# The block-scale reciprocals of six weight groups: GpSimd's power in place of VectorE's reciprocal

## The chip, the cores and the metric

The kernel runs on all 8 cores of one Trainium2 chip, one image and its text per core, with no exchange between the cores. The time is the device time of the slowest core in microseconds (us), the median of several runs. TensorE is written PE, its weight loads PEld, VectorE DVE, ScalarE ACT, GpSimd POOL, SyncE SP (here it only issues DMAs).

## The reference

Per image: 36 patches and a class row are embedded to rows of 256, put ahead of 512 text rows (549 rows in all), then one attention block with 16 heads and one feed-forward block whose inputs and weights are rounded to FP4 in blocks of 16. The part that the change touches is the rounding of the weights:

```
def fp4_quant_dequant(x):
    xb = x.reshape(shape[:-1] + (shape[-1] // BLOCK, BLOCK))
    scale = jnp.max(jnp.abs(xb), axis=-1, keepdims=True) / 6.0
    scale = jnp.maximum(scale, jnp.float32(1e-12))
    xn = xb / scale
    idx = jnp.searchsorted(_MID, jnp.abs(xn))
    q = _GRID[idx] * jnp.sign(xn) * scale
...
gate = fp4_linear(x, w_gate)
y = fp4_linear(x, w_up)
return fp4_linear(jax.nn.silu(gate) * y, w_down)
```

The three weights have 704 x 256 elements each.

## The kernel before

The 549 rows lie in five tiles (128, 128, 128, 128 and 37 rows for the projection; 101, 128, 128, 128 and 64 for the feed-forward part). The 16 heads are taken in five groups, 73 units of scores in all; for each unit PE forms the scores in PSUM (`score`), DVE takes the negated row maximum (`max`, L1286), ACT takes the exponential (`exp`, L852), and PE weighs the queries with them (`weigh`, L1117). PSUM has three slots for scores, so the three engines work a few units apart.

All engines' orders are written out by hand in one list, SCHEDULE. Each engine walks through the list and issues the steps that it has a handler for, in that order, each behind its own semaphore waits. An engine never overtakes its own waiting step.

The three weights are loaded as six groups of 128 x 704 elements (r = 0 to 5; groups 0 to 3 for gate and up, 4 and 5 for down). In each group a partition has 44 blocks of 16. Per group the steps are: `w_max` (DVE, L1205, the largest magnitude per block), `w_scale` (DVE, L1210 and L1212: two instructions on 128 x 44, the scale and a slightly smaller copy to be inverted), `w_inverse` (L1216: DVE's reciprocal of that copy, 128 x 44, in place), `w_norm` (L435, values times the inverse; on DVE as `w_norm_d` in groups 0, 1 and 4, on POOL in 2, 3 and 5), `w_abs` (ACT, L917), `w_floor` (DVE, L1221, where the group has it), `w_add` (L727 on POOL, L1225 on DVE), `w_take` (L731 or L1229), `w_quant` (L443), and then PE's transposes `turn_w`. The steps of a group are chained by one semaphore, w_done[r]. This work is spread through the attention part. The same DVE reciprocal serves the feed-forward inputs (`x_inverse`, `h_inverse`), which stay as they are.

POOL already takes powers: the inverse deviation of the layer norms (`a_rstd`, `c_rstd`, L685) is var_eps to the power of minus one half, one element per partition, the exponent coming from a constant tile `minus_half`.

In SCHEDULE the six `w_inverse` steps stand among POOL's steps as follows:

```
a_rstd.2 low.0 [w_inverse.0] rest.1 w_add.0 low.1 w_take.0 w_quant.0 [w_inverse.1] rest.3 w_quant.1
scale_q.0.0 a_rstd.4 scale_q.0.1 [w_inverse.2] w_norm.2 [w_inverse.3] low.4 w_norm.3 w_add.2 scale_q.1.0
w_take.2 w_quant.2 [w_inverse.4] w_add.3 scale_q.1.1 w_take.3 [w_inverse.5] w_norm.5 w_quant.3 w_add.4
residual.0 w_take.4 w_quant.4 scale_q.2.0 c_rstd.0
```

Of the kernel before, what the change touches and what calls it, by code (L numbers as in the profile page):

```python
# [8 lines left out]
ALU = mybir.AluOpType  # L9
# [6 lines left out]
P = 128  # L16
# [34 lines left out]
Q_MAX, Q_FLOOR, Q_SCALE, Q_INVERSE, Q_SCALED, Q_STEPS, Q_SUMMED, Q_ROUNDED, Q_DONE = range(1, 10)  # L51
# [79 lines left out]
def fusion_program(nc, patches, txt, tok_wt, tok_b, tok_cls, tok_pos, wkvq_in, bkvq_in, temp_map, w_rows, down_rows,  # L131
# [20 lines left out]
    DH = 16  # L152
    QUADS = len(HEAD_GROUPS)
    QH = max(n for _, n in HEAD_GROUPS)
    QR = QH * DH
    CH = T // P
    TAIL = T - CH * P
    PIECES = CH + 1
    heads = [n for _, n in HEAD_GROUPS]
    first_row = [h * DH for h, _ in HEAD_GROUPS]  # L160
    HALF = (T + 1) // 2
# [41 lines left out]
    NB = GROUP // BLOCK  # L203
# [8 lines left out]
    for word in SCHEDULE.split():  # L212
        step, _, bank_no = word.partition(">")
        name, *args = step.split(".")
        args = tuple(int(x) for x in args)
        words.append((name, args))
        if name == "warm":
            bank_at[name, args] = (int(bank_no), fills[int(bank_no)])
            assert int(bank_no) >= RING or not scored[int(bank_no) // 2]
            continue  # L220
        if name == "score":
            scored[args[0] % SLOTS] += 1
        if name == "first_bias":
            name, args = ("proj_k", "proj_v", "proj_q")[args[0]], (0,)
        if bank_no:
            b = int(bank_no)
            bank_at[name, args] = (b, fills[b])
            if (name, args) == ("proj_k", (LATE,)):

                bank_at["proj_v", args] = bank_at["proj_q", args] = (b, fills[b])  # L230
            if b < RING:
                if scored[b // 2]:
                    late.add((b, fills[b]))
                else:
                    early[b] += 1
            fills[b] += 1
# [15 lines left out]
    with ExitStack() as ctx:  # L252
        def sb(name, shape, dt=F32):
            return ctx.enter_context(nc.sbuf_tensor(name, shape, dt))

        def sem(name):
            return ctx.enter_context(nc.semaphore(name))
# [9 lines left out]
        def unit_scores(g):  # L267
# [5 lines left out]
        ones3 = sb("ones3", [P, P], BF16)  # L273
        part_of = sb("part_of", [3, 2])
        minus_half = sb("minus_half", [P, 1])
        zero = sb("zero", [P, 1])
        primed = sb("primed", [P, 1])
        hall = sb("h_rows", [P, TILES, D])
# [64 lines left out]
        const_set, ident_set, zero_set, exp_primed = (  # L343
            sem(n) for n in ("const_set", "ident_set", "zero_set", "exp_primed"))
# [39 lines left out]
        def floored(stage, k):  # L384


            return int((stage + "_floor", (k,)) in words)
# [4 lines left out]
        def rounded(stage, k):  # L392
            return Q_ROUNDED + floored(stage, k)

        def w_of(r):
            return Quantiser(raw[:, r * GROUP:(r + 1) * GROUP], n_home[:, r % 2, :], e_home[:, r % 2, :],
                             w_small[:, r, 0, :], w_small[:, r, 1, :], w_small[:, r, 2, :], w_done[r],
                             floored("w", r))
# [32 lines left out]
        def spread_scale(eng, q):  # L431

            eng.wait_ge(q.done, Q_INVERSE)
            m, n = q.amax.shape
            eng.tensor_tensor(blocks(q.scaled), blocks(q.values), spread(q.inverse, m, n), ALU.mult)\  # L435
                .then_inc(q.done, 1)


        def scale_back(eng, q):

            eng.wait_ge(q.done, Q_ROUNDED + q.floored)
            m, n = q.amax.shape
            eng.tensor_tensor(blocks(q.values), blocks(q.steps), spread(q.scale, m, n), ALU.mult).then_inc(q.done, 1)  # L443

        def w_norm(eng, r):

            if r >= 2:
                eng.wait_ge(w_done[r - 2], rounded("w", r - 2))
            spread_scale(eng, w_of(r))
# [23 lines left out]
        def residual(eng, k):  # L473
            m = feed[k].rows
            eng.wait_ge(attn_at[k], transfers(m))
            eng.wait_ge(feed_in[k], transfers(m) if k != LATE else 16)
            eng.tensor_tensor(hall[0:m, k, :], hall[0:m, k, :], attn[0:m, k % 2, :], ALU.add).then_inc(h2_done[k], 1)
# [168 lines left out]
        def _(pool):  # L646
# [16 lines left out]
            pool.wait_ge(const_set, 8)  # L663
            pool.memset(ones3[0:3, :], 1.0).then_inc(const_set, 1)
            pool.wait_ge(const_set, 9)

            def clear_first():

                pool.memset(x_home[:, 0:k0_cols + heads[0] * HALF], 0.0).then_inc(first_cleared, 1)
# [17 lines left out]
            def scale_q(qi, part):  # L687
# [34 lines left out]
                            .then_inc(qs_done, 1)  # L722
                pool.wait_ge(qs_done, scaled_before[qi + 1])

            def add_steps(q):
                pool.wait_ge(q.done, Q_STEPS + q.floored)
                pool.tensor_tensor(q.scaled, q.scaled, q.steps, ALU.add).then_inc(q.done, 1)  # L727

            def take_steps(q):
                pool.wait_ge(q.done, Q_SUMMED + q.floored)  # L730
                pool.tensor_tensor(q.steps, q.scaled, q.steps, ALU.subtract).then_inc(q.done, 1)  # L731
# [3 lines left out]
                 "a_rstd": lambda k: inverse_deviation(norm_of(0, k)),  # L735
                 "c_rstd": lambda k: inverse_deviation(norm_of(1, k)),
                 "scale_q": scale_q, "residual": lambda k: residual(pool, k),
                 "w_norm": lambda r: w_norm(pool, r), "w_add": lambda r: add_steps(w_of(r)),
                 "w_take": lambda r: take_steps(w_of(r)), "w_quant": lambda r: scale_back(pool, w_of(r)),
                 "x_norm": lambda k: spread_scale(pool, x_of(k)), "x_add": lambda k: add_steps(x_of(k)),  # L740
                 "x_take": lambda k: take_steps(x_of(k)), "x_quant": lambda k: scale_back(pool, x_of(k)),
                 "h_norm": lambda k: h_norm(pool, k), "h_add": lambda k: add_steps(h_of(k)),
                 "h_take": lambda k: take_steps(h_of(k)), "h_quant": lambda k: scale_back(pool, h_of(k))})

# [440 lines left out]
        def _(dve):  # L1185
# [21 lines left out]
            def block_scale(q):  # L1207

                dve.wait_ge(q.done, Q_MAX)
                dve.tensor_scalar(q.inverse, q.amax, SIXTH * SHRINK, TINY * SHRINK, ALU.mult, ALU.max)\  # L1210
                    .then_inc(q.done, 1)
                dve.tensor_scalar(q.scale, q.amax, SIXTH, TINY, ALU.mult, ALU.max).then_inc(q.done, 1)  # L1212

            def block_inverse(q):
                dve.wait_ge(q.done, Q_SCALE)
                dve.reciprocal(q.inverse, q.inverse).then_inc(q.done, 1)  # L1216

            def floor(q):

                dve.wait_ge(q.done, Q_STEPS)  # L1220
                dve.tensor_scalar(q.steps, q.steps, FLAT, None, ALU.max).then_inc(q.done, 1)  # L1221

            def add_steps(q):
                dve.wait_ge(q.done, Q_STEPS + q.floored)
                dve.scalar_tensor_tensor(q.scaled, q.steps, FLAT, q.scaled, ALU.max, ALU.add).then_inc(q.done, 1)  # L1225
# [112 lines left out]
            def final(k):  # L1338
# [8 lines left out]
                if k == LATE:  # L1347
# [9 lines left out]
                 "rest_d": lambda k: split_rest(dve, k), "low_d": lambda k: split_low(dve, k),  # L1357
                 "add_tokens": add_tokens, "bias_rest": bias_rest, "bias_low": bias_low, "max": score_max, "invert": invert,
                 "w_max": w_max, "w_scale": lambda r: block_scale(w_of(r)),
                 "w_inverse": lambda r: block_inverse(w_of(r)), "w_floor": lambda r: floor(w_of(r)),  # L1360
                 "w_norm_d": lambda r: w_norm(dve, r), "w_add_d": lambda r: add_steps(w_of(r)),
                 "w_take_d": lambda r: take_steps(w_of(r)), "w_quant_d": lambda r: scale_back(dve, w_of(r)),
                 "residual_d": lambda k: residual(dve, k), "c_stats": feed_stats,
# [52 lines left out]
```

## Time and profile before

| | |
|---|---|
| median of 3 runs | 155.97 us (154.92 to 156.91) |
| the profiled execution, its own time | 155.53 us |
| its span (slowest core, first to last instruction) | 153.4 us |
| what lies around the span | 2.1 us |
| spans of the eight cores | 149.3 to 153.4 us |
| PE, DVE, ACT, POOL busy | 85%, 83%, 65%, 45% of the span |

The busy shares are means over the whole span. Between about 27 and 105 us, the attention part, DVE is busy nearly all the time. A row of a timeline gives start, duration, engine, line and operation, and in brackets how long the engine sat idle before it and what ended that.

### The profile page before, as it was taken

Reading aid. Unit: us, or ns where it says so; the run is one execution under the profiler, and the core shown is the slowest. Engines: PE = TensorE matmul, PEld = TensorE weight load, DVE = VectorE, ACT = ScalarE, POOL = GpSimd, SP = SyncE. Lnnn points to the kernel's source line nnn. Section 1 sums busy time; section 2 is a strip of 40 time slices with the busy share of each in tenths; the row PEclk is TensorE's granted clock in tenths of the full one; section 3 lists DMA queues with packets and bytes.
Section 4 is the critical chain, followed back from the end, with each engine's and each line's share of the span. In section 5 each row is a group of like instructions: output and inputs, shape, how many; then the busy total and the mean of one; then the engine's idle time right before and its main releaser. Section 6 shows DMA issues by size and latency. Waiting matters only on the chain.

```text
span 153.4 us, 2949 instructions; the slowest of 8 cores (149.3 to 153.4 us)
## 1 busy us (share of the span) xinstructions
PE 130.5 (85%) x934; PEld 74.9 (49%) x934; DVE 127.3 (83%) x264; ACT 99.1 (65%) x252; POOL 68.5 (45%) x87
## 2 busy tenths in 40 slices
PE   6859775999797898589976899889999998979991
PEld 6646554566554233133232234344565655547781
DVE  1362894899999999999999989998779999999911
ACT  1510655868588999987999989989852631453310
POOL 7993358802421365899880153232505433130300
PEclk9955697899999999959999999999999999999999
DMA  4760188599996752354002210200021000000111
GB/s 116 172 219 0 68 152 274 137 241 210 192 367 220 169 124 78 80 135 112 0 2 53 34 43 20 55 2 0 4 46 51 2 0 4 0 27 0 34 34 51
DMA packets 14677, 13.54 MB, mean 88 GB/s; under 512 B 2776, under 2 KB 13044, under 8 KB 14663
## 3 DMA queue, kind: packets, MB, share of 16 engines
q1 hardware_dynamic: 13713, 12.46, 32.4%
q10 hardware_dynamic: 950, 0.90, 2.2%
q8 instruction: 7, 0.11, 0.3%
q14 instruction: 7, 0.06, 0.2%
HBM read 9.72 MB, written 3.64 MB: 87 GB/s over the span
## 4 chain that ended last, share of the span: by engine, by line
PE 31%; DVE 26%; ACT 12%; issue 6%; DVEq 0%; ACTq 0%
PE ps L1144 11%; DVE neg_max L1286 11%; PE ps L1117 11%; ACT probs L852 9%; PE ps L1175 5%; PE ps L1103 3%; DVE steps_home L1229 2%; DVE scaled_home L1225 1%; DVE steps_home L1221 1%; DVE temp_home L1329 1%; ACT kv_parts L753 1%; PE ps L1157 1%; DVE temp_home L443 1%; DVE w_small L1205 1%; DVE h_small L1205 1%
## 5 line engine op out<-in xcount | busy, mean ns | idle before, releaser
L852 ACT ACTIVATE probs<-ps,neg_max 128x549 f32<-128x549 f32 x73 | 51.8, 719 | 8.7 <-DVE neg_max L1286 7.7
L1286 DVE TENSOR_REDUCE neg_max<-ps 128x1 f32<-128x549 f32 x73 | 49.7, 717 | 3.9 <-PE ps L1103 3.7
L1103 PE MATMUL ps<-v_stack,k_stack 128*128 128x275 bf16 (+3 forms) x132 | 23.2, 290 | 7.7 <-ACT probs L852 7.3
L1117 PE MATMUL ps<-probs,q_scaled 128*32 128x275 f32 (+6 forms) x340 | 25.6, 398 | 0.8 <-ACT kvq L753 0.4
L1144 PE MATMUL ps<-w_gate_up_t,x_home 128*128 128x352 f32 (+2 forms) x80 | 23.2, 467 | 1.4 <-ACT x_home L753 1.3
L1103 PEld LDWEIGHTS ps<-v_stack,k_stack 128*128 128x128 bf16 (+1 forms) x132 | 7.8, 100 | 24.6 <-ACT probs L852 21.0
L1144 PEld LDWEIGHTS ps<-w_gate_up_t,x_home 128*128 128x128 f32 (+2 forms) x80 | 12.2, 174 | 9.2 <-ACT x_home L753 2.3
L1117 PEld LDWEIGHTS ps<-probs,q_scaled 128*32 128x32 f32 (+1 forms) x340 | 8.9, 111 | 13.1 <-issue 9.5
L852 ACT ACTIVATION_READ_ACCUMULATOR probs<-ps,neg_max 128x1 f32 x73 | 14.9, 204 | 0.0
L987 PE MATMUL ps<-kvq_w_home,a_normed_t 128*128 128x256 f32 x48 | 14.6, 449 | 0.0
L1175 PE MATMUL ps<-w_down_t,kvq_w_home 128*128 128x256 f32 (+5 forms) x72 | 12.6, 348 | 0.3 <-DVE temp_home L1329 0.3
L917 ACT ACTIVATE steps_home<-scaled_home 128x704 f32<-128x704 f32 (+2 forms) x11 | 8.4, 765 | 5.9 <-POOL scaled_home L435 3.4
L1103 PE MATMUL ps<-x_home 64*128 64x275 f32 (+2 forms) x64 | 10.3, 475 | 1.9 <-ACT probs L852 1.0
L1175 PEld LDWEIGHTS ps<-w_down_t,kvq_w_home 128*128 128x128 f32 (+5 forms) x72 | 9.9, 168 | 3.2 <-issue 1.7
L987 PEld LDWEIGHTS ps<-kvq_w_home,a_normed_t 128*128 128x128 f32 x48 | 10.0, 226 | 2.5 <-issue 0.6
L685 POOL TENSOR_TENSOR rstd<-var_eps,minus_half 128x1 f32<-128x1 f32 (+3 forms) x10 | 6.5, 653 | 6.4 <-DVE var_eps L1197 6.3
L443 POOL TENSOR_TENSOR w_raw<-steps_home,w_small 128x704 f32<-128x704 f32 x6 | 8.3, 1385 | 1.1 <-DVE steps_home L1229 0.8
L753 ACT ACTIVATE kvq<-ps 128x256 f32<-128x256 f32 (+2 forms) x11 | 3.8, 358 | 7.0 <-PE ps L987 6.9
L1189 DVE BATCH_NORM_STATS2 stats<-h_rows 128x6 f32<-128x256 f32 (+3 forms) x10 | 4.1, 413 | 5.0 <-DMA h_rows<-txt_dram 4.9
L727 POOL TENSOR_TENSOR scaled_home<-scaled_home,steps_home 128x704 f32<-128x704 f32 x4 | 6.7, 1673 | 3.5 <-DVE steps_home L1221 3.5
L1103 PEld LDWEIGHTS ps<-x_home 64*128 64x128 f32 (+1 forms) x64 | 5.7, 202 | 4.9 <-ACT probs L852 3.4
L753 ACT ACTIVATE kvq_w_home<-ps 128x256 f32<-128x256 f32 (+3 forms) x18 | 4.6, 320 | 5.3 <-PE ps L1157 5.2
(119 smaller groups left out, 218.5 us busy)
## 6 DMA issues: line engine op xcount, KB each, us to landing
split_scratch<-kv_parts SPq DMA_DIRECT2D x4, 384.0 KB, 3.9
w_raw<-w_rows_dram SPq DMA_DIRECT2D x4, 352.0 KB, 7.1
v_stack<-split_scratch SPq DMA_DIRECT2D x18, 68.6 KB, 3.2
k_stack<-split_scratch SPq DMA_DIRECT2D x18, 68.6 KB, 2.7
h_rows<-txt_dram SPq DMA_DIRECT2D x7, 128.0 KB, 6.1
kvq_w_home<-wkvq_dram ACTq DMA_DIRECT2D x3, 256.0 KB, 7.5
tok_w_home<-tok_wt_dram SPq DMA_DIRECT2D x2, 384.0 KB, 5.7
w_raw<-down_rows_dram SPq DMA_DIRECT2D x2, 352.0 KB, 6.5
```

Of the source, the lines that this page charges most:

```text
L443: eng.tensor_tensor(blocks(q.values), blocks(q.steps), spread(q.scale, m, n), ALU.mult).then_inc(q.done, 1)
L685: pool.tensor_tensor(ln.rstd, ln.var_eps, minus_half[0:ln.rstd.shape[0], :], ALU.pow).then_inc(ln.done, 1)
L727: pool.tensor_tensor(q.scaled, q.scaled, q.steps, ALU.add).then_inc(q.done, 1)
L753: return act.activation(target, source, ACT.Copy)
L852: act.activation(pt[:, g % PROBS, :], unit_scores(g), ACT.Exp, bias=negmax[:, qi % 2, n:n + 1], accum_out=zsum[:, qi % 2, n:n + 1]).then_i ...
L917: act.activation(q.steps, q.scaled, ACT.Abs, scale=STEP).then_inc(q.done, 1)
L987: mm = pe.matmul(bank(b, m, 0, c1 - c0), a_xt[:, k % 2, a, 0:m], wkvq[:, a, c0:c1], start=False, stop=(a == DC - 1))
L1103: mm = pe.matmul(bank(2 * slot + f, rows, o, o + s1 - s0, base), weights, columns, start=True, stop=True)
L1117: mm = pe.matmul(bank(b, 32, 0, s1 - s0, 32 * e), qs[lo:lo + k, s, c, j, :], pt[lo:lo + k, slot_of(qi, u), s0:s1], start=(c == 0), stop=(c ...
L1144: mm = pe.matmul(bank(b, m, 0, HALF_FF, m * h), c_xt[:, k % 2, a, 0:m], wgu_t[:, a, c0 + h * HALF_FF:c0 + (h + 1) * HALF_FF], start=(a == ...
L1175: mm = pe.matmul(bank(b, m, 0, n, P // 2 * side), c_ht[0:k1 - k0, k % 2, a, 0:m], wd_t[0:k1 - k0, a, n * side:n * (side + 1)], start=(a == ...
L1286: dve.tensor_reduce(negmax[:, qi % 2, n:n + 1], unit_scores(g), AX_X, ALU.max, negate=True)\
```

## The change

The step `w_inverse.r` moves from DVE's handlers to POOL's. It keeps its place in SCHEDULE. POOL computes the same 128 x 44 elements by a two-input instruction, the values to the power of a constant tile that holds minus one in all 44 columns (NB = 44). The constant tile is filled at POOL's start, with a wait behind it.

```
+        minus_one = sb("minus_one", [P, NB])
...
+            pool.memset(minus_one[:, :], -1.0).then_inc(const_set, 1)
+            pool.wait_ge(const_set, 10)
...
+            def block_inverse(q):
+                pool.wait_ge(q.done, Q_SCALE)
+                pool.tensor_tensor(q.inverse, q.inverse, minus_one[:, :], ALU.pow).then_inc(q.done, 1)
...
-                 "w_norm": lambda r: w_norm(pool, r), "w_add": lambda r: add_steps(w_of(r)),
+                 "w_inverse": lambda r: block_inverse(w_of(r)), "w_norm": lambda r: w_norm(pool, r), "w_add": lambda r: add_steps(w_of(r)),
...
-                 "w_inverse": lambda r: block_inverse(w_of(r)), "w_floor": lambda r: floor(w_of(r)),
+                  "w_floor": lambda r: floor(w_of(r)),
```

## Rows read from the trace of the kernel before

**Rows 1.** The page: its span, and part 1, busy time and share.
```profile
span 153.4 us, 2949 instructions; the slowest of 8 cores (149.3 to 153.4 us)
...
PE 130.5 (85%) x934; PEld 74.9 (49%) x934; DVE 127.3 (83%) x264; ACT 99.1 (65%) x252; POOL 68.5 (45%) x87
```

**Rows 2.** Spans of the cores: span, mean granted TensorE clock.
```profile
core 0: 153.4 us, clock 0.944
...
core 2: 149.3 us, clock 0.962
```

**Rows 3.** POOL's timeline, core 2.
```profile
24.88 1.39 POOL L443 TENSOR_TENSOR w_raw<-steps_home,w_small 128x704 f32<-128x704 f32 x1
```

**Rows 4.** The instructions on tile w_small: count, minimum, median and maximum duration in ns.
```profile
L1216 DVE RECIPROCAL w_small<-w_small x6: 410/418/428, 21.3 to 67.5; 128x44 f32<-128x44 f32 x6
```

**Rows 5.** POOL's instructions by line and shape.
```profile
L443 POOL TENSOR_TENSOR w_raw<-steps_home,w_small 128x704 f32<-128x704 f32 x6 | 8.3, 1385 | 1.1 <-DVE steps_home L1229 0.8
...
L708 POOL TENSOR_TENSOR q_scaled<-q_t,z_inv 128x48 f32<-128x48 f32 x1 | 0.3, 265 | 4.1 <-DVE z_inv L1296 4.1
```

**Rows 6.** The instructions on line 685, POOL's powers so far.
```profile
L685 POOL TENSOR_TENSOR rstd<-var_eps,minus_half x10: 541/550/1413, 5.3 to 124.3; 128x1 f32<-128x1 f32 x7, 37x1 f32<-37x1 f32 x1, 101x1 f32<-101x1 f32 x1, 64x1 f32<-64x1 f32 x1
```

**Rows 7.** DVE's timeline, 7 us and 21 to 34 us.
```profile
7.18 2.23 DVE L1201 TENSOR_SCALAR a_normed<-h_rows,mean_var,rstd 128x256 f32<-128x256 f32 x1
...
21.30 0.43 DVE L1216 RECIPROCAL w_small<-w_small 128x44 f32<-128x44 f32 x1
...
22.58 1.25 DVE L1201 TENSOR_SCALAR a_normed<-h_rows,mean_var,rstd 128x256 f32<-128x256 f32 x1
...
26.48 0.73 DVE L1286 TENSOR_REDUCE neg_max<-ps 128x1 f32<-128x549 f32 x1 [2.22 <-PE ps L1103]
...
30.64 0.18 DVE L1212 TENSOR_SCALAR w_small<-w_small 128x44 f32<-128x44 f32 x1
...
32.62 0.88 DVE L435 TENSOR_TENSOR scaled_home<-w_raw,w_small 128x704 f32<-128x704 f32 x1
```

**Rows 8.** POOL's timeline, 7 us and 22 to 31 us.
```profile
7.25 2.01 POOL L672 MEMSET k_stack<- 32x2304 f32 x1
...
22.23 1.44 POOL L464 TENSOR_TENSOR kv_rest<-kvq,kv_parts 128x512 f32<-128x512 f32 x1 [1.10 <-ACT kv_parts L753]
...
28.82 1.39 POOL L443 TENSOR_TENSOR w_raw<-steps_home,w_small 128x704 f32<-128x704 f32 x1
```

**Rows 9.** PE's timeline, 23 to 29 us.
```profile
23.88 0.44 PE L962 MATMUL ps<-ident,a_normed 128*128 128x128 f32 x2 [1.67 <-DVE a_normed L1201]
25.16 3.77 PE L1103 MATMUL ps<-x_home 64*128 64x275 f32 x16 [0.84 <-ACT a_normed_t L753]
```

**Rows 10.** POOL's timeline, 50 to 76 us.
```profile
50.05 1.39 POOL L435 TENSOR_TENSOR scaled_home<-w_raw,w_small 128x704 f32<-128x704 f32 x1
55.20 1.15 POOL L470 TENSOR_TENSOR kv_parts<-kv_rest,kv_parts 37x512 bf16<-37x512 f32 x1 [3.76 <-ACT kv_parts L753]
56.31 1.38 POOL L435 TENSOR_TENSOR scaled_home<-w_raw,w_small 128x704 f32<-128x704 f32 x1
...
65.30 1.68 POOL L727 TENSOR_TENSOR scaled_home<-scaled_home,steps_home 128x704 f32<-128x704 f32 x1 [0.64 <-DVE steps_home L1221]
...
73.42 1.68 POOL L727 TENSOR_TENSOR scaled_home<-scaled_home,steps_home 128x704 f32<-128x704 f32 x1 [0.46 <-DVE steps_home L1221]
75.06 0.73 POOL L477 TENSOR_TENSOR h_rows<-h_rows,x_home 101x256 f32<-101x256 f32 x1
```

**Rows 11.** ACT's timeline, 55 to 60 us.
```profile
55.98 0.79 ACT L917 ACTIVATE steps_home<-scaled_home 128x704 f32<-128x704 f32 x1
...
58.75 0.80 ACT L917 ACTIVATE steps_home<-scaled_home 128x704 f32<-128x704 f32 x1
```

**Rows 12.** DVE's timeline, 54 to 76 us.
```profile
54.79 0.17 DVE L1212 TENSOR_SCALAR w_small<-w_small 128x44 f32<-128x44 f32 x1
...
75.98 0.41 DVE L1189 BATCH_NORM_STATS2 stats<-h_rows 101x6 f32<-101x256 f32 x1
```

## The prediction, made before the change was built

> **What bounds the kernel now.** I read the page's first part, then the list of cores, then the timelines of DVE, POOL, PE and ACT where the six reciprocals lie. The page gives a span of 153.4 us, 2.1 us less than the profiled execution's own 155.53 us, which in turn is 0.3% under the median of 155.97; DVE is busy 83% of it, POOL 45% [rows 1]. These shares say that POOL has room on average. They don't say that it has room where the six steps stand, so the timelines must.
>
> The reader should first see how a delay early on reaches the end. Core 2 ends 4.1 us before core 0 [rows 2], and POOL's `w_quant.0` starts on it at 24.88 us [rows 3] against 28.82 us on core 0 [rows 8]: 3.9 of those 4.1 us are there already before 29 us. From there on nothing gives a delay back. The attention part is a loop through PE, DVE and ACT with every engine in a fixed order, so I count a wait of DVE or ACT inside it in full, and call that a slight overestimate.
>
> **What is removed.** Six DVE reciprocals of 128 x 44, median 418 ns [rows 4]. Their records overlap their neighbours' by some 0.08 us, so each gives DVE back about 0.34 us where DVE is what ends last: 6 x 0.34 = 2.0 us at most.
>
> **What is added, and its price.** POOL gets a constant tile (one small memset and a wait) and six powers on 128 x 44. No row shows such a power, and this is the disputed number; I call it p. Bounds from both sides:
> - Below: a two-input multiply of 128 x 48 took 265 ns, one of 128 x 704 took 1385 ns [rows 5]; that is (1385 - 265) / 656 = 1.7 ns a column and 0.18 us fixed. A power on one column took 0.541 us at least, and the median is 0.550, whether on 37, 64, 101 or 128 partitions [rows 6]. It costs 0.36 us more than a multiply of one column would. If that surplus is paid once per instruction, p = 0.265 + 0.36 = 0.63 us.
> - Above: if it is paid for every column, p = 0.54 + 43 x 0.36 = 16 us.
>
> The ends lie 25 times apart and no row decides: the surplus doesn't depend on the partitions, so it is not worked off lane by lane, but one column can't show what the second costs. Neither row is nearer, so I take the geometric middle, p = 3.2 us, about one sixth of the surplus for each further column. That is an estimate, no more.
>
> Here a rule of the Trainium skill bears: "GPSIMD Engine Reference", section 8, says that for elementwise work DVE is structurally about twice as fast. By that rule p would be an estimated 0.84 us, and the change would come out as the first rival below; section 7 of the same page says that a chain of dependent fp32 operations pays its latency on every element unless several are unrolled, which points to the upper end. No row here shows either for a power.
>
> **The six places, in order of time.** "Delay" is against the trace of before.
> - Group 0. DVE took the reciprocal at 21.30 us and the `w_norm_d.0` straight behind it [rows 7]. Now DVE waits there for POOL, which has nothing else to do (`rest.1` begins at 22.23 [rows 8]). DVE's idle 2.22 us before the first maximum at 26.48 [rows 7] look like cover and are none: `a_norm.2` (22.58) is queued on DVE behind `w_norm_d.0`, PE's transposes waited 1.67 us for it, and the first scores at 25.16 waited for the copy of these [rows 9]. So the wait goes straight into the start of attention. Delay: p - 0.33 by the count of instructions. But `rest.1` on POOL would now start just when DVE starts again, and the two hold each other up: `a_norm.2` took 1.25 us, to 23.83, where POOL's `rest.1` ended at 23.67 [rows 7, 8]. With that, up to p. I take p - 0.1 = 3.1 us.
> - Group 1. POOL is free from 30.21 us (28.82 + 1.39 [rows 8]), the scale is ready at 30.82, and DVE has `scale_k.2` and two maxima to do ahead of `w_norm_d.1`, which began at 32.62 [rows 7]. The power is done at 30.97 + p. Delay: p - 1.65 = 1.55 us, and -0.34 if p is under 1.3.
> - Group 2. The power runs from 50.05, `w_norm.2` behind it ends at 51.44 + p [rows 10], ACT takes it up only at 55.98 [rows 11]. Cover 4.5 us, so nothing is late; DVE saves 0.34 us. If p is over 4.5, ACT waits p - 4.5, with the exponentials queued behind.
> - Group 3. The scale is ready at 54.96 [rows 12]. `low.4` (1.1 us) and `w_norm.3` (1.38) follow the power on POOL [rows 10], so `w_norm.3` ends at about 57.6 + p; ACT took it up at 58.75 [rows 11]. Delay of ACT, with the exponentials behind: p - 1.1 = 2.1 us, and -0.34 if p is under about 0.8. DVE's saving goes into the wait.
> - Groups 4 and 5. From 63 to 76 us POOL has no room but 0.64 us before `w_add.3` and 0.46 us before `w_add.4` [rows 10]. Both powers stand in this row of work, and `residual.0` at its end (75.06 + 0.73 = 75.79 [rows 10]) releases DVE's `c_stats.0` at 75.98 [rows 12], with maxima queued behind it. Delay: 2p - 0.64 - 0.46 - 0.19 = 2p - 1.3 = 5.1 us.
> - The constant tile. POOL's start is some 0.1 to 0.25 us later. What that does lies in a race: on core 0 `a_norm.0` took 2.23 us at 7.18, to 9.41 [rows 7], beside a memset of POOL from 7.25 to 9.26 [rows 8]. Shifted, that may fall either way. On the slowest core it can give about 1 us back (the other cores lie close behind) or cost 0.25; I take nothing.
>
> Sum for p from 1.65 to 4.5: (p - 0.1) + (p - 1.65) - 0.34 + (p - 1.1) + (2p - 1.3) = 5p - 4.5. With p = 3.2 that is +11.5 us, 155.5 + 11.5 = **167 us**. Beyond p = 4.5 the wait of group 2 and no saving there make it 6p - 8.7. At p = 0.63 the terms are 0.5 - 0.34 - 0.34 - 0.34 + 0 = -0.5 us.
>
> DVE's two-port instructions are a further price of a long power, if it holds them up as POOL's other instructions do [rows 7, 8]. `w_floor.2` and `w_floor.4` would meet it. POOL sets the pace there already, so I add nothing.
>
> **Rivals.**
> - *The power is cheap per column* (p up to 1.5). Then only group 0's wait and the crowded stretch cost something, and DVE's savings pay for it: -0.5 us at 0.63, +3.0 us at 1.5 (1.4 from group 0, -0.15 from 1, -0.34 from 2, 0.4 from 3, 1.7 from 4 and 5). So 155 to 158.5 us, within 2%. This is the case on the other side: one mechanism, six small powers in POOL's gaps, and it decides up to p = 1.5. For it: the surplus of a single power is only 0.36 us. Against: the surplus is twice the whole fixed cost of a multiply, for a single column. Chance 0.25.
> - *The power is serial in its columns* (p from 5 to 16). Then each of the six steps stops the whole loop: 6p - 8.7 gives +21 us at 5, +39 us at 8 and +87 us at 16, so 177 to 243 us, with 195 us at p = 8. For it: the surplus of 0.36 us is there for a single column, and is paid again for each if nothing overlaps. Against: no row, only that such a power would be 60 times the shortest multiply of its size. Chance 0.33.
> - *DVE's relief shows* (faster by over 2%). It needs all 2.0 us and a further 1.1 us from the race at the start, with no wait for POOL at all. The wait of group 0 alone speaks against it. Chance 0.02.
>
> **How the numbers follow.** A measurement of this kernel can tell about 2% from no change, 3.1 us. The forecast, p from 1.5 to 5, gives 158 to 177 us and has 0.40. Faster 0.02, within 2% 0.25, slower 0.73. The range should leave out 2 in 10: below 155.2 us lies some 0.06 (the cheap end with luck at the start), and I cut the serial case at p = 11, which is 6 x 11 - 8.7 = +57, so 213 us, with some 0.13 beyond. It is wide because p is unknown; the forecast alone would have 158 to 177.
>
> **What would show it.** In the new trace: the length of POOL's power on 128 x 44, which settles p at once; DVE idle before `w_norm_d.0` by p less 0.4 us, and the first maximum later by as much; DVE idle before `w_norm_d.1` by p less 1.3; ACT idle before `w_abs.3`, and before `w_abs.2` only if p is over 4.5; DVE idle before `c_stats.0`, ended by POOL; DVE's busy sum lower by 2.5 us (6 x 0.418). The prediction is wrong if p lies far from 3.2, or if the delays are as said and the loop makes up for them later.

## The result, and the profile after

The changed kernel takes 193.17 us (median of 4 runs, 192.86 to 194.61) against 155.44 us of the kernel before beside it: 37.7 us more, ratio 1.248 (95% interval 1.241 to 1.255). The forecast was slower, 167 us, inside 155.2 to 213. So the sign was right, the time lies in the wide range, and the size was three times too small: 11.5 us forecast, 37.7 measured. Medians here and below are over all executions of a kernel; ratios leave out those in a slower state that some executions are in, whatever the kernel (one die more than 1% longer at a lower clock, or the whole more than 1.5% above the kernel's fastest).

The page of the profile after, its span and first part; these answer to [rows 1]:

```profile
span 190.7 us, 2951 instructions; the slowest of 8 cores (188.4 to 190.7 us)
...
PE 141.0 (74%) x934; PEld 78.7 (41%) x934; DVE 125.6 (66%) x258; ACT 100.2 (53%) x252; POOL 112.9 (59%) x94
```

POOL is busy 44.4 us more, and the other engines are idle for a larger share of a longer span. The list of instructions of the new line (L730) answers to [rows 4, 6]: count, minimum, median and maximum in ns.

```profile
L730 POOL TENSOR_TENSOR w_small<-w_small,minus_one x6: 7387/7400/7672, 18.0 to 99.0; 128x44 f32<-128x44 f32 x6
```

One power lasts 7.4 us where I had taken 3.2. The waits that the prediction named are all there. DVE's timeline of the slowest core (5) at groups 0, 1 and 4 (against [rows 7], core 0), with the idle time before each row and its releaser in brackets:

```profile
25.46 1.83 DVE L436 TENSOR_TENSOR scaled_home<-w_raw,w_small 128x704 f32<-128x704 f32 x1 [7.51 <-POOL w_small L730]
27.21 0.40 DVE L1208 TENSOR_SCALAR a_normed<-h_rows,mean_var,rstd 128x256 f32<-128x256 f32 x1
...
30.91 0.73 DVE L1293 TENSOR_REDUCE neg_max<-ps 128x1 f32<-128x549 f32 x1 [2.24 <-PE ps L1110]
...
43.23 0.89 DVE L436 TENSOR_TENSOR scaled_home<-w_raw,w_small 128x704 f32<-128x704 f32 x1 [5.64 <-POOL w_small L730]
...
94.21 2.28 DVE L436 TENSOR_TENSOR scaled_home<-w_raw,w_small 128x704 f32<-128x704 f32 x1 [3.93 <-POOL w_small L730]
```

ACT's timeline at groups 2 and 3 (against [rows 11]):

```profile
70.03 0.79 ACT L924 ACTIVATE steps_home<-scaled_home 128x704 f32<-128x704 f32 x1 [2.93 <-POOL scaled_home L436]
...
79.82 0.79 ACT L924 ACTIVATE steps_home<-scaled_home 128x704 f32<-128x704 f32 x1 [6.90 <-POOL scaled_home L436]
```

POOL's timeline from 86 to 112 us, the crowded stretch of groups 4 and 5 (against [rows 10]):

```profile
86.50 7.60 POOL L730 TENSOR_TENSOR w_small<-w_small,minus_one 128x44 f32<-128x44 f32 x1 [1.19 <-DVE w_small L1219]
94.08 1.66 POOL L734 TENSOR_TENSOR scaled_home<-scaled_home,steps_home 128x704 f32<-128x704 f32 x1
...
98.98 7.67 POOL L730 TENSOR_TENSOR w_small<-w_small,minus_one 128x44 f32<-128x44 f32 x1
106.79 1.38 POOL L436 TENSOR_TENSOR scaled_home<-w_raw,w_small 128x704 f32<-128x704 f32 x1
108.14 1.38 POOL L444 TENSOR_TENSOR w_raw<-steps_home,w_small 128x704 f32<-128x704 f32 x1
109.48 1.67 POOL L734 TENSOR_TENSOR scaled_home<-scaled_home,steps_home 128x704 f32<-128x704 f32 x1
111.11 0.72 POOL L478 TENSOR_TENSOR h_rows<-h_rows,x_home 101x256 f32<-101x256 f32 x1
```

From 86.50 us on POOL has no gap over 0.15 us until `residual.0` (L478), and the list of waits shows `c_stats.0` held 7.2 us for it:

```profile
DVE scaled_home L436 <- POOL w_small L730: 17.1, 3, 7.5
...
DVE stats L1196 <- POOL h_rows L478: 7.2, 1, 7.2
```

To see where time enters and where some of it leaves again, I took four marks from the timelines of all eight cores: the first row maximum, PE's token product (behind group 1), `c_stats.0` (behind group 5), and the span. The table has medians over the cores of one profiled execution each, and the shift against before. The last three kernels are experiments of the next section.

| | first maximum | token product | `c_stats.0` | span |
|---|---|---|---|---|
| before | 22.8 | 35.5 | 74.0 | 152.1 |
| after | 30.1 (+7.4) | 50.4 (+14.9) | 111.7 (+37.7) | 189.3 (+37.2) |
| 18 columns | 26.2 (+3.4) | 40.1 (+4.7) | 87.5 (+13.5) | 165.0 (+12.9) |
| only group 0 | 30.2 (+7.4) | 42.4 (+7.0) | 80.5 (+6.6) | 157.8 (+5.7) |
| only group 1 | - | 42.5 (+7.1) | 79.0 (+5.0) | 156.4 (+4.3) |

In the changed kernel everything is lost before `c_stats.0`, and nothing behind it.

### The profile page after: what moved, and what is told of

Read it like the earlier page. It is cut to its first block, busy times and chain, and to the rows that moved or that the text cites. A ratio compares the mean times of both kernels' runs of the same rounds, so it can differ in the third digit from the quotient of the medians.

```text
span 190.7 us, 2951 instructions; the slowest of 8 cores (188.4 to 190.7 us)
## 1 busy us (share of the span) xinstructions
PE 141.0 (74%) x934; PEld 78.7 (41%) x934; DVE 125.6 (66%) x258; ACT 100.2 (53%) x252; POOL 112.9 (59%) x94
## 4 chain that ended last, share of the span: by engine, by line
PE 32%; POOL 30%; DVE 20%; issue 11%; ACT 5%; DVEq 0%; POOLq 0%; ACTq 0%
POOL w_small L730 20%; PE ps L1151 9%; PE ps L1124 6%; DVE neg_max L1293 6%; PE ps L1182 4%; ACT probs L859 3%; PE ps L1110 3%; POOL scaled_home L734 3%; PE ps L994 2%; PE ps L951 2%; POOL steps_home L738 2%; POOL scaled_home L436 1%; POOL w_raw L444 1%; DVE w_small L1212 1%; PE ps L1030 1%
## 5 line engine op out<-in xcount | busy, mean ns | idle before, releaser
L730 POOL TENSOR_TENSOR w_small<-w_small,minus_one 128x44 f32<-128x44 f32 x6 | 44.9, 7475 | 2.6 <-DVE w_small L1219 2.6
L1110 PE MATMUL ps<-v_stack,k_stack 128*128 128x275 bf16 (+3 forms) x132 | 27.9, 348 | 21.1 <-ACT probs L859 20.6
L1124 PE MATMUL ps<-probs,q_scaled 128*32 128x275 f32 (+6 forms) x340 | 29.0, 440 | 4.0 <-POOL q_scaled L711 3.1
L1110 PEld LDWEIGHTS ps<-v_stack,k_stack 128*128 128x128 bf16 (+1 forms) x132 | 9.2, 112 | 42.4 <-ACT probs L859 34.7
L1151 PE MATMUL ps<-w_gate_up_t,x_home 128*128 128x352 f32 (+2 forms) x80 | 24.3, 482 | 1.4 <-ACT x_home L760 1.3
L436 DVE TENSOR_TENSOR scaled_home<-w_raw,w_small 128x704 f32<-128x704 f32 x3 | 5.0, 1667 | 17.1 <-POOL w_small L730 17.1
L969 PE MATMUL ps<-ident,a_normed 128*128 128x128 f32 (+1 forms) x10 | 2.3, 312 | 9.9 <-DVE a_normed L1208 9.9
L711 POOL TENSOR_TENSOR q_scaled<-q_t,z_inv 128x64 f32<-128x64 f32 (+2 forms) x5 | 2.1, 411 | 12.1 <-issue 8.0
```

Source lines behind the costliest of these rows:

```text
L730: pool.tensor_tensor(q.inverse, q.inverse, minus_one[:, :], ALU.pow).then_inc(q.done, 1)
L1110: mm = pe.matmul(bank(2 * slot + f, rows, o, o + s1 - s0, base), weights, columns, start=True, stop=True)
L1124: mm = pe.matmul(bank(b, 32, 0, s1 - s0, 32 * e), qs[lo:lo + k, s, c, j, :], pt[lo:lo + k, slot_of(qi, u), s0:s1], start=(c == 0), stop=(c ...
L1151: mm = pe.matmul(bank(b, m, 0, HALF_FF, m * h), c_xt[:, k % 2, a, 0:m], wgu_t[:, a, c0 + h * HALF_FF:c0 + (h + 1) * HALF_FF], start=(a == ...
```

## The experiments

**The price by size.** `e_widths`:

```
-pool.tensor_tensor(q.inverse, q.inverse, minus_one[:, :], ALU.pow)
+pool.tensor_tensor(q.inverse[0:m, 0:n], q.inverse[0:m, 0:n], minus_one[0:m, 0:n], ALU.pow)
...
+block_inverse(w_of(r), (P, P, P, P, 16, 64)[r], (2, 8, 22, 33, 44, 44)[r])
```

> The changed kernel, but the power covers only part of each group's 128 x 44 scales: 2, 8, 22 and 33 columns on all partitions in groups 0 to 3, and 44 columns on 16 and on 64 partitions in groups 4 and 5 (the columns and partitions not covered keep the scale itself, so the weights come out differently). Theory 'serial in the columns', a line through 0.54 us for one column and 7.40 for 44, 0.16 us a column: 0.70, 1.66, 3.9, 5.6 us, and 7.4 for both of the last two, whatever the partitions. Rival 'one-time cost of the first power of this kind or a step at some width': the six times don't lie on that line. Rival 'work goes with the elements': the last two shorter, 1.4 and 3.9 us.

Its POOL timeline, the rows of line 730:

```profile
17.79 0.70 POOL L730 TENSOR_TENSOR w_small<-w_small,minus_one 128x2 f32<-128x2 f32 x1 [0.21 <-DVE w_small L1219]
...
28.87 1.66 POOL L730 TENSOR_TENSOR w_small<-w_small,minus_one 128x8 f32<-128x8 f32 x1 [1.17 <-DVE w_small L1219]
...
48.00 3.85 POOL L730 TENSOR_TENSOR w_small<-w_small,minus_one 128x22 f32<-128x22 f32 x1
...
53.94 5.67 POOL L730 TENSOR_TENSOR w_small<-w_small,minus_one 128x33 f32<-128x33 f32 x1 [0.21 <-DVE w_small L1219]
...
68.83 7.60 POOL L730 TENSOR_TENSOR w_small<-w_small,minus_one 16x44 f32<-16x44 f32 x1 [1.18 <-DVE w_small L1219]
...
81.30 7.68 POOL L730 TENSOR_TENSOR w_small<-w_small,minus_one 64x44 f32<-64x44 f32 x1
```

A straight line: (7.40 - 0.70) / 42 = 0.16 us for each column and 0.38 us fixed, and about the same for 16 and 64 partitions as for 128 (7.60 and 7.68 against 7.39 to 7.67). Both rivals fall. The whole kernel took 174.8 us in the one run, 20.3 us over the kernel before beside it. The prediction's terms with these six lengths (0.70, 1.66, 3.85, 5.67, 7.60, 7.68) give 0.6 + 0.0 - 0.3 + 4.6 + 14.0 = 18.8 us.

**The same queue without the length.** `e_multiply`:

```
-pool.tensor_tensor(q.inverse, q.inverse, minus_one[:, :], ALU.pow)
+pool.tensor_tensor(q.inverse, q.inverse, minus_one[:, :], ALU.mult)
```

> The changed kernel with a multiplication in the power's place: same engine, operands, waits and position (the inverses are left out, minus the scale stands in their place). Theory 'only the length of the power costs': with p = 0.26 us the terms are 0 to 0.26 for group 0, -0.34 each for groups 1 to 3 and nothing for 4 and 5, so 0.8 us under the kernel before, ratio 0.995 (0.990 to 1.000). Rival 'the hand-over to GpSimd and its place in that queue cost by themselves': slower than before by 3 us or more, ratio over 1.02.

154.73 us against 154.49, ratio 1.0006 (0.998 to 1.003). The rival, 3 us or more from the hand-over, falls: the 38 us come from the power's length. But 0.8 us of gain were forecast (ratio 0.995), and none came. Its instructions on line 730:

```profile
L730 POOL TENSOR_TENSOR w_small<-w_small,minus_one x6: 278/280/931, 18.2 to 68.6; 128x44 f32<-128x44 f32 x6
```

**The constant tile alone.** `e_tile_only`: the tile is set and waited for, no reciprocal moves (the list of groups that go to POOL is empty):

```
+            pool.memset(minus_one[:, :], -1.0).then_inc(const_set, 1)
+            pool.wait_ge(const_set, 10)
...
+ON_POOL = ()
```

> Only the constant tile and the wait behind it; all six reciprocals on VectorE as before. Theory: nothing to be measured, ratio 0.995 to 1.003. Rival 'the shifted start loses or wins a race against VectorE': 1 us either way, ratio 0.993 or 1.007.

154.73 us, ratio 1.001 (0.998 to 1.004). It costs nothing that can be measured, as forecast.

**Each place by itself.** `e_only_0`, `e_only_1`, `e_only_2`, `e_only_3` and `e_only_45` are the changed kernel with

```
+ON_POOL = (0, )
...
+"w_inverse": lambda r: block_inverse(w_of(r)) if r in ON_POOL else None    (POOL)
+"w_inverse": lambda r: None if r in ON_POOL else block_inverse(w_of(r))    (DVE)
```

and the list of groups changed from one to the next.

> Only group 0's reciprocal is a power on GpSimd, the other five are VectorE's. Theory (the prediction's term p - 0.1 with p = 7.4): +7.3 us, ratio 1.047. Rival 'VectorE's idle time before the first maximum covers part': 2.2 us less, +5.1, ratio 1.033.

> Only group 1's. Theory (p - 1.65): +5.75 us, ratio 1.037. Rival 'the loop makes up part of it later': under +4 us, ratio under 1.026.

> Only group 2's. Theory (p - 4.5, ScalarE's wait for the norm): +2.9 us, ratio 1.019. Rival 'covered, and VectorE's 0.34 us show': ratio 0.998.

> Only group 3's. Theory (p - 1.1): +6.3 us, ratio 1.041. Rival 'the loop makes up part of it later': under +4 us.

> Only the reciprocals of groups 4 and 5 are powers on GpSimd, those of groups 0 to 3 are VectorE's. Theory (2p - 1.3 with p = 7.4, GpSimd full from 63 to 76 us): +13.5 us, ratio 1.087. Rival 'VectorE's own wait ahead of group 4's norm adds to it': +16 us or more. Rival 'the two powers overlap with other waits and part is given back': under +11 us.

| power on POOL in | prediction's term, p = 7.4 | measured ratio (95%) | on some 154.6 us |
|---|---|---|---|
| group 0 | p - 0.1 = 7.3 | 1.036 (1.031 to 1.040) | 5.5 |
| group 0, once more | 7.3 | 1.047 (1.040 to 1.054) | 7.3 |
| group 1 | p - 1.65 = 5.75 | 1.033 (1.030 to 1.036) | 5.0 |
| group 2 | p - 4.5 = 2.9 | 1.017 (1.014 to 1.021) | 2.7 |
| group 3 | p - 1.1 = 6.3 | 1.046 (1.041 to 1.050) | 7.0 |
| groups 4 and 5 | 2p - 1.3 = 13.5 | 1.091 (1.083 to 1.099) | 14.0 |

The terms hold to within 1 us once p is known, except in the first run of group 0. Its ratio rests on two of its four executions (159.82 and 160.55 us; the others took 162.26 and 162.80), and by it alone the forecast of 1.047 misses and the rival of 1.033 would stand. The median of all four is 6.7 us above the kernel before beside it, that of the run once more 7.8 us, and the first maximum came 7.4 us later, where that rival wants some 5. So the rival falls, and the term is known to about 1 us only. For group 1 the forecast of 1.037 lies just above the interval, for group 3 that of 1.041 at its lower end. The singles sum to 34 to 36 us, all six together cost 37.7.

**The prediction's own length.** `e_18_columns`:

```
+pool.tensor_tensor(q.inverse[:, 0:18], q.inverse[:, 0:18], minus_one[:, 0:18], ALU.pow)
```

> The changed kernel with a power over 18 of the 44 columns in every group (the other columns keep the scale), which by 0.16 us a column lasts 3.26 us, the length that the prediction had taken. Theory 'only p was wrong': 5p - 4.5 = +11.8 us, ratio 1.076. Rival 'the sum over the places was too large too, since the run of group 0 alone gave 5.5 us where 7.3 were due': +8 to +10 us, ratio 1.052 to 1.065.

168.84 us, ratio 1.092 (1.086 to 1.097), 14.1 us. The power lasts 3.23 us by its median:

```profile
L730 POOL TENSOR_TENSOR w_small<-w_small,minus_one x6: 3217/3230/3506, 17.8 to 79.1; 128x18 f32<-128x18 f32 x6
```

At p = 3.23 my sum, 5p - 4.5, is 11.7 us, so with the p that I had assumed the kernel would have come out 2.4 us above it. The rival (8 to 10 us) falls, and the forecast of this run (1.076) misses too: "only p was wrong" is nearly but not wholly true. In the table of marks the start is as forecast (+3.4 against 3.1), and the surplus enters between the token product and `c_stats.0`: 8.8 us, where the terms of groups 2 to 5 give -0.34 + 2.1 + 5.2 = 7.0.

**What DVE's relief is worth.** `e_one_column`: the kernel before, DVE's reciprocal over one column.

```
+dve.reciprocal(q.inverse[:, 0:1], q.inverse[:, 0:1]).then_inc(q.done, 1)
```

> The kernel before, all six reciprocals on VectorE, but over 1 of the 44 columns (the other columns keep the scale): VectorE is relieved of 6 x 0.3 us, and GpSimd has nothing added. Theory of the prediction 'VectorE sets the pace, so its relief shows': 1.5 to 1.9 us faster, ratio 0.988 to 0.990. Rival 'the relief is lost among other waits', for which the multiplication's 1.0006 speaks: 0 to 0.5 us, ratio 0.997 to 1.0.

153.65 us against 154.53 by the medians, 0.9 us less; ratio 0.987 (0.980 to 0.995), 2 us, but from two of the four executions (151.94 and 153.04 us; the others took 154.26 and 154.34). So the relief shows, as 1 to 2 us of the 1.8 that VectorE is relieved of, and its size is not settled. Then `e_multiply_0123` and `e_multiply_45`, the multiplication in part of the groups (`ON_POOL = (0, 1, 2, 3)` and `(4, 5)`), asked where a hand-over loses it:

> As the multiplication run, but only groups 0 to 3 go to GpSimd (a multiplication in the power's place), groups 4 and 5 keep VectorE's reciprocal. The run with one column showed that VectorE's relief is worth 2 us; the multiplication in all six showed nothing gained, so some 2 us are lost at the hand-over. Theory 'they are lost in groups 4 and 5, where GpSimd is full': this one gains, ratio 0.990 to 0.995. Rival 'they are lost in groups 0 to 3, the wait ahead of the start among them': 0.998 to 1.003.

> The other half: a multiplication on GpSimd in groups 4 and 5, VectorE's reciprocal in 0 to 3. Theory: 1.003 to 1.008, the two extra GpSimd instructions (0.5 and 0.9 us in the earlier trace) pushing residual.0 back. Rival: 0.995 to 0.999, the relief of two reciprocals.

They gave 0.997 (0.994 to 1.001) and 1.001 (0.998 to 1.003). Each lies between its two forecasts. They lean to the crowded groups 4 and 5, whose multiplications take 0.49 and 0.93 us on POOL's timeline instead of 0.28, but settle nothing.

**TensorE's clock after a stop.** `e_only_0_warm` and, since it left the question open, `e_only_0_warm_42`, beside `e_only_0_again` on one chip: group 0 alone on POOL, and

```
-turn_x.2>2
+warm.24.2>7 turn_x.2>2        (and warm.42.2>7)
```

> As with only group 0 on GpSimd, and TensorE, which sits idle for 7.4 us there, multiplies the identity 24 times in a bank that is free. Theory 'part of a stop's price is TensorE's lower clock after it': clock near 1.0 at the first scores, the first row maximum comes 2.65 us after the end of a_norm.2 instead of 3.30, and the time is 0.5 to 1 us under that of only group 0. Rival 'the clock costs nothing, since VectorE and ScalarE set the pace': the same time as only group 0.

The step multiplies the identity 24 (or 42) times in a free bank of PSUM. The 24 products were done 3.8 us before the stop ended, and the granted clock was 0.50 again at the first scores. 162.25 us, ratio 1.050 (1.045 to 1.055): the forecast gain is not there, and as the clock was low all the same, this says nothing on its price.

> Only group 0 on GpSimd once more, as the one to compare with for the next kernel on the same chip: ratio 1.036 to 1.045, first row maximum at 30.1 us.

> With 42 multiplications of the identity in TensorE's stop instead of 24, which ended 3.8 us before the stop did and left the clock at half. At 0.115 us for each of their 84 records they now last until the normed rows arrive at 26.9 us. Theory 'part of a stop's price is the lower clock after it': clock near 1.0 from 27 to 30.5 us, first row maximum 0.5 to 0.7 us earlier than in the run beside it, and the time 0.3 to 0.7 us less (ratio 0.002 to 0.005 lower). Rival 'the lower clock costs nothing at the end': first maximum earlier or not, the time is the same.

The stretches 19 to 27 us of the span (mostly the stop), 27 to 30.5 (first scores) and 30.5 to 36, without the products (core 6) and with 42 of them (core 3). Each row gives the busy time of PE, PEld, DVE, ACT and POOL, and then the granted clock, the DMA share and GB/s:

```profile
19.00:27.00 8.00, 0.56 (x5) 0.25 (x3) 2.16 (x2) 0.46 (x1) 6.76 (x2) 0.71 0.44 79
27.00:30.50 3.50, 2.26 (x10) 1.62 (x12) 0.89 (x2) 1.67 (x5) 2.53 (x2) 0.50 0.24 68
30.50:36.00 5.50, 5.43 (x30) 3.22 (x27) 4.87 (x11) 3.23 (x8) 3.27 (x3) 0.81 0.68 118
```

```profile
19.00:27.00 8.00, 8.00 (x75) 8.00 (x74) 2.09 (x2) 0.22 (x1) 7.00 (x2) 1.00 0.34 86
27.00:30.50 3.50, 2.05 (x18) 1.57 (x16) 1.27 (x4) 1.91 (x5) 2.29 (x2) 1.00 0.25 68
30.50:36.00 5.50, 4.55 (x27) 2.86 (x26) 5.06 (x11) 3.52 (x9) 3.51 (x3) 1.00 0.70 119
```

The run of group 0 once more gave 1.047, just above the 1.036 to 1.045 expected, with the first maximum at 30.1 us as expected. With the 42 products the clock is 1.00 where it was 0.50 (2.4 instead of 1.2 GHz), and the first maximum comes at 29.6 to 29.9 us on six cores instead of 30.1 (on the other two at 30.7). The times are 160.67 us with, 162.29 without: ratios 1.040 (1.035 to 1.046) and 1.047 (1.040 to 1.054). The intervals overlap, and the difference of 1.6 us is more than the first maximum moved. The marks of the two profiled executions speak against a price of the clock: with the products the token product comes 0.5 us earlier (41.7 against 42.2 us), but `c_stats.0` at 80.1 against 80.0, and the two took 160.66 and 160.70 us. Nor is a low clock at the first scores new. The kernel before, core 0, in a stretch of its first scores:

```profile
25.10:26.80 1.70, 1.64 (x8) 1.39 (x10) 0.32 (x1) 0.00 (x0) 1.70 (x2) 0.50 0.69 225
```

There too the clock is 0.50, behind waits of PE of 1.67 and 0.84 us [rows 9]. So group 0's power didn't bring the low clock to the first scores, and what filling its stop is worth in the end stays open.

**A candidate against both.** `e_one_scale`: the kernel before, with one DVE instruction fewer per quantisation; the scale is larger by a relative 2 to the -21.

```
-dve.tensor_scalar(q.inverse, q.amax, SIXTH * SHRINK, TINY * SHRINK, ALU.mult, ALU.max)
+dve.tensor_scalar(q.scale, q.amax, SIXTH * SHRINK, TINY * SHRINK, ALU.mult, ALU.max)
...
-dve.tensor_scalar(q.scale, q.amax, SIXTH, TINY, ALU.mult, ALU.max).then_inc(q.done, 1)
...
-dve.reciprocal(q.inverse, q.inverse).then_inc(q.done, 1)
+dve.reciprocal(q.inverse, q.scale).then_inc(q.done, 1)
```

> A candidate against both kernels: nothing moves to GpSimd. The scale is formed once, in the slightly enlarged form, and serves both as the scale and as the reciprocal's input (a relative change of 2 to the -21 in the scale), so VectorE has one instruction fewer in each of 16 quantisations, 0.1 us each by the distance of their starts. Theory 'VectorE's relief shows where nothing waits for GpSimd': 1 to 1.6 us faster, ratio 0.990 to 0.994. Rival: below 0.5 us, 0.997 to 1.0.

154.01 us against 154.71, ratio 0.998 (0.994 to 1.001). The forecast of 0.990 to 0.994 missed, and the rival, under 0.5 us, fits by the ratio (0.4 us): better by its median, and not distinguishable from the kernel before.

## Why the prediction was wrong

- **The power's length p: the step that failed.** The prediction bounded it by 0.63 and 16 us and took "the geometric middle, p = 3.2 us, about one sixth of the surplus for each further column". It is 7.4 us. The surplus of one column, 0.36 us, is 0.16 us for the column and 0.20 us once: nearer to half than to one sixth. A geometric middle is a rule of thumb, and I used it where no row spoke. With 7.4 the prediction's own 6p - 8.7 gives 35.7 us, 191 us in all, against 193.2 measured. The range of 155.2 to 213 held the result only because it was made wide for this unknown. The rival "serial in its columns" is what happened, with a chance of 0.33; it should have been the likeliest, as the argument against it named no row.
- **Two rules of the Trainium skill.** By the Trainium skill, "GPSIMD Engine Reference", section 8 (DVE is about twice as fast for elementwise work), p would have been an estimated 0.84 us. The trace has 7.4 us for the power against 0.418 for DVE's reciprocal, 18 times, and the measurement decides. By section 7 of the same page of the Trainium skill, a chain of dependent float32 operations pays its latency on every element. That points the right way, and no run here shows that it is the cause.
- **Group 0: right.** DVE waited 7.51 us, the idle time before the first maximum stayed (2.24 us), so it was no cover, and the first maximum moved by 7.4 against 7.3 forecast.
- **Group 1: the wait right (5.64 us), its effect undersized by 1.75 us.** At the token product the shift grows by 7.5 us, not 5.75. The prediction left out PE's clock. From the chain of the kernel after, behind the wait:

```profile
43.23 0.07 DVE scaled_home L436
43.29 0.74 issue
44.04 0.43 DVE kvq L1261
...
44.51 0.40 PE ps L989
44.91 1.75 PE ps L994 x4
```

  PE's timeline of the kernel after, core 5, then its stretch from 45 to 47 us, columns as above:

```profile
44.70 1.95 PE L994 MATMUL ps<-kvq_w_home,a_normed_t 128*128 128x256 f32 x4
...
46.66 1.91 PE L994 MATMUL ps<-kvq_w_home,a_normed_t 128*128 128x256 f32 x4
```

```profile
45.00:47.00 2.00, 2.00 (x6) 1.45 (x6) 1.56 (x4) 1.86 (x6) 0.00 (x0) 0.50 0.93 147
```

  The same two lots of products in the kernel before, core 0, and their stretch:

```profile
34.10 1.03 PE L987 MATMUL ps<-kvq_w_home,a_normed_t 128*128 128x256 f32 x4
...
35.07 1.03 PE L987 MATMUL ps<-kvq_w_home,a_normed_t 128*128 128x256 f32 x4
```

```profile
34.00:36.00 2.00, 2.00 (x12) 1.45 (x10) 1.83 (x4) 1.92 (x6) 0.00 (x0) 1.00 1.06 339
```

  Behind PE's stop of 5.15 us the clock is 0.50, and the two lots take 1.8 us more than at 1.00, on the chain that ends last: that is as much as the excess. In the run of group 1 alone they take 1.95 and 1.91 us on every core, to 0.01. With 18 columns, where PE stopped for 0.7 to 1.4 us, they take 1.08 and 1.03, and group 1 adds 1.3 us where its term gives 1.6. The run of group 1 alone has +7.1 us at the token product and only +4.3 in its span, so there the loop gives some back.
- **Groups 2 and 3: right.** ACT idles 2.93 us (p - 4.5 = 2.9) and 6.90 us (p - 1.1 = 6.3).
- **Groups 4 and 5: right in sum** (14.0 us alone against 13.5). DVE's own wait before group 4's norm, 3.93 us, was not among my terms; it lies inside the same full stretch of POOL, and the rival by which it adds to the delay (16 us or more) fell.
- **"From there on nothing gives a delay back": wrong as evidence, and roughly right as a rule.** I compared cores 2 and 0. The third core would have spoken against it. Core 1 of the kernel before, its span, then its timelines of DVE and POOL:

```profile
core 1: 152.4 us, clock 0.944
```

```profile
22.76 0.73 DVE L1286 TENSOR_REDUCE neg_max<-ps 128x1 f32<-128x549 f32 x1 [2.22 <-PE ps L1103]
```

```profile
25.11 1.39 POOL L443 TENSOR_TENSOR w_raw<-steps_home,w_small 128x704 f32<-128x704 f32 x1
```

  It starts 3.7 us ahead of core 0 (25.11 against 28.82 [rows 8]) and ends 1.0 us ahead (152.4 against 153.4 [rows 2]). So 2.7 us of 3.7 came back on core 0. The runs of groups 0 and 1 alone show the same in part: +7.4 and +7.1 us at the mark, +5.7 and +4.3 in the span.
- **DVE's relief, 2.0 us at most where DVE ends last: fits the one-column run** (0.9 us by medians, 2 us by the ratio), and lost as soon as POOL has to hand the result over (1.0006 with a multiplication).
- **The race at the start: nothing** (1.001).
- **DVE's busy sum** fell by 1.7 us, not 2.5. Two of its three norms of weights now run beside POOL's work: they take 1.83, 0.89 and 2.28 us, where before only the third did so (0.89, 0.88 and 1.84), 1.4 us more in all. `a_norm.2` got 0.85 us of it back (0.40 instead of 1.25).

At each length the kernel is 1 to 2.5 us slower than the terms say (0.28, 3.2 and 7.4 us of power: +0.9, +2.4, +2.0 us). At 7.4 us the marks place it. The start and group 1 give 14.9 us against terms of 13.05, an excess as large as what the low clock costs behind group 1's stop, and the groups behind give 22.8 us against 22.7. What stays open is the other two: at 3.2 us the excess enters in groups 2 to 5, and with the multiplication DVE's relief is lost at a place that no run shows.

## What to carry to other kernels

A price read off one size is no price. Where the trace has an operation at a single width only, say so, carry the upper bound (the full surplus paid for every column) as a case with as much weight as the middle, and measure two widths first. Before an engine is relieved, look who must now wait for the result and what is queued behind that wait; here the relief was worth 2 us at most, and a hand-over with the shortest instruction tried, 0.28 us, left nothing of it. And when cores of one execution are used as an experiment, use all of them.

## What the runs showed of the hardware

- GpSimd's power on float32 takes 0.38 us and 0.16 us for each column, from 2 to 44 columns (0.70 us for 2, 3.23 for 18, 7.40 for 44), and no less for 16 partitions (7.60 us) than for 128. VectorE's reciprocal of 44 columns takes 0.42 us, GpSimd's multiplication 0.28.
- A power doesn't hold up VectorE as GpSimd's other instructions do. The prediction left this open. In the kernel after, DVE's two-input subtraction and two of its tensor-scalar instructions ran at their usual length in the middle of powers that lasted from 61.01 to 68.40 and from 69.89 to 77.28 us (DVE's timeline):

```profile
64.45 0.67 DVE L465 TENSOR_TENSOR kv_rest<-kvq,kv_parts 37x512 f32<-37x512 f32 x1
...
72.67 0.52 DVE L1228 TENSOR_SCALAR steps_home<-steps_home 128x704 f32<-128x704 f32 x1
73.10 0.18 DVE L1217 TENSOR_SCALAR w_small<-w_small 128x44 f32<-128x44 f32 x1
```

  All eight cores show the same: inside a power the three take 0.67 to 0.68, 0.52 and 0.17 to 0.18 us, and where the last two overlap another GpSimd instruction they take 0.98 to 1.08 and 0.50 to 0.89. Before, `a_norm.2` beside GpSimd's `rest.1` took 1.25 us instead of 0.40, and one beside a memset 2.23 [rows 7, 8].
- Behind a stop of TensorE its granted clock was 0.50: behind 7.4 us at the first scores of group 0 alone, behind 5.2 us at the products of group 1, and in the kernel before behind 1.67 and 0.84 us at its first scores (core 0). At 0.50 eight products took 3.9 us instead of 2.1. 42 products of the identity in the stop of 7.4 us kept the clock at 1.00; 24 of them, ending 3.8 us early, did not.
